# A triangular solve that computes two rows at a time, with the coupling inside each pair folded into the coefficients

### What is the reference?

```python
    probs = jax.nn.softmax(logits + causal_mask, axis=-1)
    L = jnp.eye(s, dtype=probs.dtype) - jnp.tril(probs, -1)
    rhs = jnp.diagonal(probs, axis1=-2, axis2=-1)[..., None] * v
    A = jax.scipy.linalg.solve_triangular(L, rhs, lower=True)
```

### What does the change do?

The solver computes rows 2m and 2m + 1 of a sub-block in the same four instructions, over the keys 0 to 2m + 1. For that, the new `join_pairs` first multiplies each even row's coefficients by the coefficient that ties the odd row to it, and adds them to the odd row's: four instructions on VectorE, and one that sets the even rows' diagonals to one. GpSimd now sets the diagonal in two instructions, zero for even rows and one for odd ones. `join_pairs` stands behind `add_before`, and for all sub-blocks but the first ahead of `add_later`, which waits for TensorE's sums.

```diff
-        prod = sb("prod", [P, HD, SUB])
+        prod = sb("prod", [P, HD, 2, SUB])
...
-    ops = 4 * (SUB - 1)
+    ops = 4 * (SUB // 2)
...
-                nc.gpsimd.memset(diag, 1.0).then_inc(own_done, 1)
+                nc.gpsimd.memset(diag[:, 0::2], 0.0)
+                nc.gpsimd.memset(diag[:, 1::2], 1.0).then_inc(own_done, 1)
...
+            def join_pairs(c):
+                dve.wait_ge(own_done, 2 * c + 2)
+                q = c * SUB
+                parts = []
+                for m0, keys in ((0, SUB // 2), (SUB // 4, SUB)):
+                    even = slice(q + 2 * m0, q + 2 * m0 + SUB // 2, 2)
+                    odd = slice(q + 2 * m0 + 1, q + 2 * m0 + SUB // 2, 2)
+                    link = Pn.rearrange("p q k -> p (q k)")[:, (q + 2 * m0 + 1) * SUB + 2 * m0:(q + 2 * m0 + SUB // 2) * SUB:2 * SUB + 2]
+                    part = prod[:, m0 // 2:m0 // 2 + 4, :, :].rearrange("p d j k -> p (d j) k")[:, :, 0:keys]
+                    parts.append((part, odd, keys))
+                    nc.vector.tensor_tensor(part, Pn[:, even, 0:keys],
+                                            link.rearrange("p (m a) -> p m a", a=1).broadcast_to([P, SUB // 4, keys]),
+                                            ALU.mult).then_inc(base_done, 1)
+                for i, (part, odd, keys) in enumerate(parts):
+                    dve.wait_ge(base_done, base.n + i + 1)
+                    nc.vector.tensor_tensor(Pn[:, odd, 0:keys], Pn[:, odd, 0:keys], part, ALU.add).then_inc(base_done, 1)
+                base.n += 4
+                first = c * SUB * SUB
+                base(nc.vector.memset(Pn.rearrange("p q k -> p (q k)")[:, first:first + (SUB - 2) * (SUB + 1) + 1:2 * (SUB + 1)], 1.0))
...
                 add_before(c)
+                join_pairs(c)
                 if c:
                     add_later(c)
-                dve.wait_ge(own_done, 2 * c + 2)
                 k0 = t0 + c * SUB
-                for r in range(1, SUB):
-                    n = ops * c + 4 * (r - 1)
+                for m in range(SUB // 2):
+                    n = ops * c + 4 * m
+                    keys = 2 * m + 2
                     for i in range(2):
-                        if r > 1:
+                        if m:
                             dve.wait_ge(row_done, n - 1 + i)
                         ds = slice(i * HD // 2, (i + 1) * HD // 2)
-                        nc.vector.tensor_tensor(prod[:, ds, 0:r + 1], A[:, ds, k0:k0 + r + 1],
-                                                Pn[:, c * SUB + r:c * SUB + r + 1, 0:r + 1].broadcast_to([P, HD // 2, r + 1]),
+                        nc.vector.tensor_tensor(prod[:, ds, :, 0:keys],
+                                                A[:, ds, k0:k0 + keys].rearrange("p d (a k) -> p d a k", a=1).broadcast_to([P, HD // 2, 2, keys]),
+                                                Pn[:, c * SUB + 2 * m:c * SUB + 2 * m + 2, 0:keys].rearrange("p (a j) k -> p a j k", a=1).broadcast_to([P, HD // 2, 2, keys]),
                                                 ALU.mult).then_inc(row_done, 1)
                     for i in range(2):
                         dve.wait_ge(row_done, n + 1 + i)
                         ds = slice(i * HD // 2, (i + 1) * HD // 2)
-                        nc.vector.tensor_reduce(A[:, ds, k0 + r], prod[:, ds, 0:r + 1], AX_X, ALU.add).then_inc(row_done, 1)
+                        nc.vector.tensor_reduce(A[:, ds, k0 + keys - 2:k0 + keys], prod[:, ds, :, 0:keys], AX_X, ALU.add).then_inc(row_done, 1)
```

### What did one profiled run look like?

How to read it: one execution, slowest core, us unless ns; L and a number is a source line. 1 busy time by engine, 2 the same in 40 slices (tenths; PEclk the granted TensorE clock), 3 DMA queues, 4 the chain that set the end, 5 groups by cost and what they waited for, 6 DMA issues and landing times. The chain is left out here.

```text
span 1369.4 us, 29557 instructions
## 1 busy us (share of the span) xinstructions
PE 979.6 (72%) x10741; PEld 772.7 (56%) x10762; DVE 901.0 (66%) x3559; ACT 464.5 (34%) x1066; POOL 334.7 (24%) x390
## 2 busy tenths in 40 slices
PE   5376499990647134986779976879986788987754
PEld 5165399990512022665656565756665676766653
DVE  5656282224779344889878889778878882049867
ACT  2233244444224100431225521225541127951215
POOL 1277155550027363011220011210002131012221
PEclk9989699995559667986679976679996689987767
DMA  9398588855116874520314410313411203421018
GB/s 222 43 202 230 129 239 245 228 145 159 32 39 182 262 190 118 144 59 11 80 36 118 106 52 10 102 44 106 126 55 36 79 26 115 137 61 42 25 31 232
DMA packets 241824, 153.95 MB, mean 112 GB/s; under 512 B 80432, under 2 KB 226096, under 8 KB 241424
## 3 DMA queue, kind: packets, MB, share of 16 engines
q1 hardware_dynamic: 232528, 133.04, 37.8%
q0 software_dynamic: 9152, 19.02, 4.2%
HBM read 96.76 MB, written 55.24 MB: 111 GB/s over the span
## 5 line engine op out<-in xcount | busy, mean ns | idle before, releaser
L1184 DVE TENSOR_REDUCE mx<-banks 128x1 f32<-128x384 f32 (+3 forms) x352 | 202.9, 635 | 56.6 <-PE banks L1108 50.8
L1364 DVE TENSOR_TENSOR prod<-A,Kst_Pn 128x8 f32<-128x8 f32 (+30 forms) x992 | 183.1, 228 | 0.6
L1370 DVE TENSOR_REDUCE A<-prod 128x4 f32<-128x8 f32 (+30 forms) x992 | 177.7, 223 | 0.0
L1164 ACT ACTIVATE Eoff<-banks 128x256 f32<-128x256 f32 (+2 forms) x192 | 114.9, 598 | 86.7 <-PE banks L1093 77.6
L800 POOL DMA_INDIRECT o_dram<-step_o,step_to x80 | 80.2, 1003 | 250.2 <-ACT step_o L789 238.0
L1166 ACT ACTIVATE Ed<-banks 128x256 f32<-128x256 f32 x256 | 98.0, 383 | 111.1 <-PE banks L1093 111.1
L1104 PE MATMUL banks<-masks,identb 128*128 128x128 bf16 (+2 forms) x352 | 89.0, 253 | 60.9 <-DMA Qmax<-q_stack 51.0
L1091 PE MATMUL banks<-Qexp,Kst_Pn 128*128 128x256 bf16 x640 | 115.4, 282 | 21.4 <-DMA Qmax<-q_stack 15.2
L1299 POOL TENSOR_TENSOR A<-A,Kst_Pn 128x256 f32<-128x256 f32 x16 | 14.5, 905 | 439.1 <-DVE Kst_Pn L1329 439.1
L1108 PE MATMUL banks<-Kst_Pn,Qmax 128*128 128x128 bf16 (+3 forms) x491 | 115.6, 305 | 0.0
L756 PE MATMUL banks<-step_xT,step_w 128*128 128x256 f32 x320 | 104.5, 484 | 2.1 <-issue 1.5
(11 more groups left out here) (197 smaller groups left out, 1817.0 us busy)
## 6 DMA issues: line engine op xcount, KB each, us to landing
Kst_Pn<-k_stack SPq DMA_DIRECT2D x32, 512.0 KB, 4.1
rows_dram<-blank SPq DMA_DIRECT2D x12, 858.0 KB, 12.1
e_w<-in_L_w1T_dram SPq DMA_DIRECT2D x39, 256.0 KB, 3.2
e_w<-in_L_w2T_dram SPq DMA_DIRECT2D x39, 256.0 KB, 3.4
Qmax<-q_stack SPq DMA_DIRECT2D x64, 96.0 KB
Qexp<-q_stack SPq DMA_DIRECT2D x64, 96.0 KB
Kst_Pn<-k_stack SPq DMA_DIRECT2D x16, 384.0 KB, 4.1
step_xt<-rows_dram SPq DMA_DIRECT2D x40, 132.0 KB, 2.4
```

What stands on the lines that cost most here:

```text
L1164: nc.scalar.activation(Eoff[:, n % 4, 0:I, :, :].rearrange("p j h q -> p (j h q)"), big[n % n_big][:, 0:I * 2 * P], ACT.Exp, scale=scale)
L1184: nc.vector.tensor_reduce(out, logits, AX_X, ALU.max, negate=True).then_inc(max_done, 1)
L1364: nc.vector.tensor_tensor(prod[:, ds, 0:r + 1], A[:, ds, k0:k0 + r + 1], Pn[:, c * SUB + r:c * SUB + r + 1, 0:r + 1].broadcast_to([P, HD / ...
L1370: nc.vector.tensor_reduce(A[:, ds, k0 + r], prod[:, ds, 0:r + 1], AX_X, ALU.add).then_inc(row_done, 1)
```

### How fast was the old version?

| What | Value |
|---|---|
| Time, median of 3 runs | 1374.09 us (1368.44 to 1375.2) |
| Span of the profiled execution | 1369.4 us |
| VectorE busy in the span | 901.0 us (66%) |
| TensorE matmuls busy in the span | 979.6 us (72%) |
| Multiplications of the solver, line 1364 | 992 instructions, 183.1 us busy |
| Sums of the solver, line 1370 | 992 instructions, 177.7 us busy |

### What was expected?

VectorE's row-by-row solve was taken as the bound, with TensorE's tiles nearly as long: TensorE's 48.6 us of waits less four times 1.6, about 42 us, less new handovers, gave 40 us and 1334 us, range 1325 to 1347.

### Did it help?

The edit saved 2.4% of the run time.

| | before | after |
|---|---|---|
| Time, median | 1372.45 us (4 runs) | 1339.87 us (4 runs) |
| Ratio, 95% interval | | 0.9764 (0.9743 to 0.9786) |
| Span of the profiled execution | 1369.4 us | 1340.7 us |
| VectorE instructions | 3559 | 2679 |
| Multiplications and sums of the solver, busy | 183.1 + 177.7 us | 129.4 + 126.3 us |

The kernel is 32.6 us faster (29 to 35 by the interval). The two profiled spans differ by 28.7 us. The median of the kernel before has one run more than the three of the table ahead of the change.

The account below looks back on a forecast made before the run.

Parts of the forecast that it names:

- The cost of a pair step: Sub-block solves on VectorE: sixteen steps of 16 to 256 elements take about 13.3 us, 4.4 us less for each solve.
- that fear: Strongest way to end slower: four-dimensional operands cost about twice per element, a solve about 22 us; chance of slower 0.03.
- The joining of the coefficients ahead of a sub-block's solve: Four joining instructions and memset add about 1.4 us, on the path only in each block's first sub-block, elsewhere hidden.
- TensorE's waits for solved rows: Of 48.6 us in 12 waits about 42 us go; no gain in the four three-tile sub-blocks.
- The 1.6: Wait left on TensorE in each block's first sub-block, where 3.0 of 4.59 us should go.
- The new handovers from one engine to the next: A little taken off the gain of about 42 us, leaving 40 us.

### Why was the prediction right, and where it was off?

The time was forecast as 1334 us, and measured as 1339.87 us, inside the range of 1325 to 1347 us: 32.6 us less than before, where 40 were forecast. The main cause of the gain is as forecast: VectorE solves a sub-block of 32 rows in 16 steps of four instructions in place of 31, in 13.37 us in place of 17.69 us, and TensorE, which waited 48.6 us in all for solved rows, waits 7.1 us. With the expert tiles left out of both kernels, the pairs alone were worth 65.6 us (1371.89 to 1306.25 us).

Point by point:

- The cost of a pair step. The forecast of 13.3 us for a solve, from the added time for each added element in the single rows, was met: 13.37 us. The forecast feared that the four-dimensional operands with the repeated pair cost twice as much for each element. They cost nothing more: at 128 elements each, the two multiplications of a step took 0.40 us from their start to the start of the sums in either kernel, and at 256 elements 0.67 us, 0.34 for each, where the single rows' 66 ns and 1.03 ns an element give 0.33. (The price put on that fear, 1435 us, is 61 us above the 1374 it started from; sixteen solves of 22 us in place of 17.69 us would add 69.) The Trainium skill, "VectorE: DVE Perf Modes", section "Rules for kernel authors", advises for chained operations to minimize their count and not the semaphores; the trace agrees as to the count, as the change kept the semaphore behind every instruction, took 960 solver instructions away and made the solve 4.32 us shorter.
- The joining of the coefficients ahead of a sub-block's solve. Forecast at 1.4 us and hidden outside the first sub-block of a block: it takes 1.24 us, VectorE's waits for TensorE's sums shrank from 38.2 to 25.2 us, and VectorE still waits in all twelve other sub-blocks. Right.
- TensorE's waits for solved rows. About 42 us of the 48.6 were to go, with a rest of 1.6 us in the first sub-block of each block and nothing gained in the third: 41.5 us went, the rests are 2.91, 0.91, 1.98 and 1.30 us, and the third sub-blocks took 118.4 us in all four blocks, 118.7 before. The 1.6 was read from one block, and holds as the mean (1.8) more than block by block. The cap exists because the tiles are nearly as long as the solve: without tiles the pairs took 62.3 us out of TensorE's waits, with them 41.5.
- The new handovers from one engine to the next. This is the term that was mis-sized: the forecast took off a little for them, some 2 us, and the stretches from the blocks' last transposes of solved rows to the next stage grew by 10.4 us in all. The step that failed is to let a block's end move with TensorE's waits, without a look at GpSimd. While TensorE waited 3 to 4 us for the last rows, GpSimd sent off the last tile's results unseen, by two scatters (indirect DMAs); without that wait the two scatters end last, and the next stage began 2.85 us after the second one's shown end. With the last tile's scatters of the first three blocks moved into the next stage, TensorE's gap behind the second block fell from 5.15 to 2.05 us (9.3 us less behind the three blocks) and the time to 0.9677 (0.9649 to 0.9705) of before; the same move in the kernel before changed nothing (1.0005, 0.9988 to 1.0022). For the fourth block, 3.0 of the 10.4 us, no run moved the scatter, so the cause is not shown there; its program waits for the scatters by itself. What fills the 2.85 us was not separated. The Trainium skill, "Perfetto Trace Analysis", section "DMA Instruction — SWDGE (GPSIMD)", says that the shown end of such a transfer is the end of descriptor generation, not of the data's movement; no run here shows which of the two the block waits for.

So of the 65.6 us that the pairs are worth by themselves, by this account 62.3 - 41.5 = 20.8 us are capped by TensorE's tiles and 10.4 us go at the blocks' ends, which leaves 34.4 us; measured were 32.6 us. With the scatter moved, the kernel was 46.0 us under the one before (1370.0 to 1324.03 us).

### What carries over to other kernels?

Before a chain is shortened, add up the waits of the engine that waits for it: here that sum, 48.6 us, and not the chain's own saving of 65.6 us, was what the gain could be taken from while the other work ran beside it (32.6 us came, and 46.0 us with the scatter moved). A wait that goes away may also have hidden the work of the engines that nobody looked at: list at each barrier when every engine ends, and by how much each may come forward before another is last. A chain of short dependent instructions is shortened by doing two dependent steps at once, if what couples them can be folded into the coefficients ahead of time, in a place where the engine waits anyway.

### What did the runs show of the hardware?

The eight transposes of a block's last sub-block ran at either level of TensorE's clock. In the second block before, with 3.60 us of idle time ahead of them, they took 1.97 us at a granted clock of 0.50 (1.2 GHz); with pairs, behind running tiles, they took 1.04 us at 1.00 (2.4 GHz). The views of these two stretches, before and after (length, busy time and instructions by engine, granted clock, share and GB/s of the DMA engines):

```profile
913.40:915.40 2.00, 1.97 (x8) 1.57 (x8) 0.00 (x0) 0.83 (x1) 0.00 (x0) 0.50 0.10 33
```

```profile
894.30:895.40 1.10, 1.08 (x10) 0.85 (x9) 0.00 (x0) 0.77 (x2) 0.15 (x1) 1.00 0.00 0
```

That gave back some 0.9 us at the end of three blocks, which is in the account of the blocks' ends. The idle time alone doesn't settle the level. In the third block before, the same transposes came behind a longer wait and took 1.10 us, at a mean granted clock of 0.90:

```profile
1137.21 1.10 PE L1248 MATMUL banks<-ident_c,A 128*128 128x128 f32 x8 [4.06 <-DVE A L1370]
```

And the transposes of the second and third sub-block of the second block with pairs had no wait ahead, but 32 small transposes (32 x 32), and took 1.91 and 1.94 us at 0.50. What decides the level was not isolated.

The tiles' work cost the kernel before nothing on balance: without the tiles and the loads of their weights one run took 1371.89 us, beside 1370.0 us with them. In the first block the third sub-block became 1.7 us shorter and the other three 0.4 to 0.6 us longer.
